# Order of the first loads and of the first TensorE work in an early-fusion transformer block

### Which function is being tuned?

```python
def reference(x, txt, ...):
    h = gelu(einsum('bnk,kd->bnd', unfold(x), weight) + bias)   # tokens of the images
    h = concatenate([h, txt], axis=1)                           # 4 + 128 tokens, 64 features
    h = h + attn(layernorm(h), Wq, Wk, Wv)                      # softmax over 132 keys
    h = h + ffn(layernorm(h), ...)                              # 4 heads x 4 experts, causal softmax, gates
    return h
```

### Which lines change?

On SyncE's queue the four text transfers go ahead of the upper half of the images; on ScalarE's queue the constants `kA` (with the identity for turning) go ahead of the other half. TensorE turns chunks 0 and 1 before the product with the images, which is now the function `tok_project`, and chunks 2 and 3 behind it; the turn of the tokens comes after all four. The token keys come after z and v of chunk 2, and the token z after z of chunk 3. ScalarE copies chunks 0 and 1 ahead of the Gelu and chunks 2 and 3 behind it, and VectorE scales chunk 3 ahead of the tokens' centring.

```diff
@@ block.sync
-            sp.dma_start(xs2[0:PH], x.rearrange("b c r w -> r (b c) w")).then_inc(s_x_in, 16)
             for q in range(CHUNKS):
                 rows = slice(q * CB, (q + 1) * CB)
                 sp.dma_start(text[:, rows, :], txt[rows, :, :].rearrange("b t d -> t b d")).then_inc(s_txt[q], 16)
+            sp.dma_start(xs2[0:PH], x.rearrange("b c r w -> r (b c) w")).then_inc(s_x_in, 16)
@@ block.scalar
             act.dma_start(k64[:], c64).then_inc(s_k64, 16)
+            act.dma_start(kA[:], ca).then_inc(s_ca, 16)
             act.dma_start(xs2[PH:P, :, 0:D - 1], x.rearrange("b c r w -> r (b c) w")[:, :, 1:D]).then_inc(s_x_in, 16)
-            act.dma_start(kA[:], ca).then_inc(s_ca, 16)
...
                 square1(c_)
+            turned(0, banks[0])
+            turned(1, banks[1])
             tok_gelu()
             act.dma_start(k128[:], c128).then_inc(s_cst, 16)
             act.dma_start(masks_f, masks).then_inc(s_mk, 16)
             act.activation(warm[:, 1:2], w("tok_b"), ACT.Exp)
-            turned(0, banks[0])
-            turned(1, banks[1])
+            turned(2, banks[2])
+            turned(3, banks[3])
             tok_out()
-            turned(2, banks[2])
             tok_square()
-            turned(3, banks[3])
@@ block.vector
             scale1(2)
+            scale1(3)
             dve.wait_ge(s_ka, KA.at("tok"))
             tok_center(tok[:], k_st, k_xc[:], "ns")
-            scale1(3)
@@ block.tensor
-            pe.wait_ge(s_x_in, 32)
-            pe.wait_ge(s_w_in, 16)
-            for i in range(PW2):
-                mm = pe.matmul(banks[7][0:D, 0:P], tokw_sb[:, i, :], xs2[:, :, 2 * i:2 * i + STEP * (NTOK - 1) + 1:STEP],
-                               start=(i == 0), stop=(i == PW2 - 1))
-            mm.then_inc(s_kp, 1)
             pe.wait_ge(s_ca, 16)
+
+            def tok_project():
+                pe.wait_ge(s_x_in, 32)
+                pe.wait_ge(s_w_in, 16)
+                for i in range(PW2):
+                    mm = pe.matmul(banks[7][0:D, 0:P], tokw_sb[:, i, :], xs2[:, :, 2 * i:2 * i + STEP * (NTOK - 1) + 1:STEP],
+                                   start=(i == 0), stop=(i == PW2 - 1))
+                mm.then_inc(s_kp, 1)
...
             turn_tokens(0, banks[0])
             turn_tokens(1, banks[1])
-            tok_turned()
+            tok_project()
             turn_tokens(2, banks[2])
             turn_tokens(3, banks[3])
+            tok_turned()
             make_z(0, banks[4])
             make_v(0, banks[5])
             make_z(1, banks[6])
             make_v(1, banks[0])
-            tok_keys()
             make_z(2, banks[1])
             make_v(2, banks[2])
+            tok_keys()
+            make_z(3, banks[3])
             tok_z()
-            make_z(3, banks[3])
             pe.wait_ge(s_zc, 1)
             make_v(3, banks[4])
```

### What did one profiled run look like?

How to read it: one execution, slowest core, us unless ns; L and a number is a source line. 1 busy time by engine, 2 the same in 40 slices (tenths; PEclk the granted TensorE clock), 3 DMA queues, 4 the chain that set the end, 5 groups by cost and what they waited for, 6 DMA issues and landing times.

```text
span 402.4 us, 8418 instructions
## 1 busy us (share of the span) xinstructions
PE 325.0 (81%) x2789; PEld 208.1 (52%) x2823; DVE 277.2 (69%) x740; ACT 196.4 (49%) x524; POOL 191.2 (48%) x269
## 2 busy tenths in 40 slices
PE   1678989876899899988989889898998979976330
PEld 1556767753565565655655556465555535544210
DVE  4826787646647955967895896787679586748643
ACT  1342666434555456555654645565555544544210
POOL 4440133348646353348338626733852762342651
PEclk9959999989999999999999999999999995989655
DMA  9630000233533432222322232232222212000000
GB/s 182 122 152 2 2 1 2 66 76 80 128 82 84 94 77 59 70 62 52 73 61 63 67 79 55 53 72 60 64 72 67 57 46 67 4 1 15 0 11 20
DMA packets 54492, 24.13 MB, mean 60 GB/s; under 512 B 31120, under 2 KB 53328, under 8 KB 54448
## 3 DMA queue, kind: packets, MB, share of 16 engines
q1 hardware_dynamic: 47472, 16.88, 18.6%
q0 software_dynamic: 2768, 3.72, 3.5%
q10 hardware_dynamic: 4208, 2.98, 2.8%
HBM read 4.59 MB, written 1.08 MB: 14 GB/s over the span
## 4 chain that ended last, share of the span: by engine, by line
PE 34%; DVE 23%; POOL 16%; issue 9%; ACT 8%; SPq 1%; DMA 1%; ACTq 1%; DVEq 0%; POOLq 0%
POOL arena L701 4%; POOL arena L710 4%; DVE mx L1311 4%; PE bank L1888 3%; PE bank L1862 3%; POOL parts L652 2%; ACT o_flat L979 2%; PE bank L1861 2%; PE bank L1719 2%; PE bank L1875 2%; DVE arena L1458 2%; PE bank L1769 2%; PE bank L1672 2%; PE bank L1773 1%; PE bank L1961 1%
## 5 line engine op out<-in xcount | busy, mean ns | idle before, releaser
L1311 DVE TENSOR_REDUCE mx<-bank 128x4 f32<-128x512 f32 (+1 forms) x96 | 63.4, 683 | 36.4 <-PE bank L1773 36.3
L979 ACT ACTIVATE o_flat<-bank 128x512 f32<-128x512 f32 x128 | 69.5, 591 | 24.9 <-PE bank L1862 24.9
L652 POOL TENSOR_TENSOR parts<-rest,parts 128x388 bf16<-128x388 f32 x32 | 29.5, 923 | 74.1 <-ACT parts L902 74.1
L1862 PE MATMUL bank<-qstack,kstack 99*128 99x512 bf16 x128 | 50.2, 392 | 3.3 <-issue 2.4
L1769 PE MATMUL bank<-masks_sb 128*128 128x512 bf16 x93 | 36.1, 388 | 10.6 <-DVE mx L1311 9.4
L898 ACT ACTIVATE parts<-bank 128x388 bf16<-128x388 f32 x32 | 15.8, 493 | 54.8 <-PE bank L1720 54.8
L1773 PEld LDWEIGHTS bank<-kstack,qstack 96*128 96x128 bf16 x512 | 30.9, 98 | 15.2 <-issue 1.3
L1861 PE MATMUL bank<-masks_sb 128*128 128x512 bf16 x97 | 38.4, 395 | 0.0
L1773 PE MATMUL bank<-kstack,qstack 96*128 96x128 bf16 (+1 forms) x512 | 37.8, 206 | 0.2
L1875 PE MATMUL bank<-o_flat,va 128*32 128x512 f32 x256 | 34.1, 605 | 3.7 <-ACT o_flat L979 3.1
L1888 PE MATMUL bank<-k,o_flat 128*128 128x84 f32 x256 | 36.7, 288 | 0.0
(11 more groups left out here) (313 smaller groups left out, 699.5 us busy)
## 6 DMA issues: line engine op xcount, KB each, us to landing
qstack<-parts SPq DMA_DIRECT2D x160, 64.0 KB, 2.3
kstack<-parts SPq DMA_DIRECT2D x160, 16.5 KB, 1.9
qstack<-parts POOLq DMA_DIRECT2D x32, 64.0 KB, 2.3
arena<-in_txt SPq DMA_DIRECT2D x4, 256.0 KB, 8.7
h1c<-arena SPq DMA_DIRECT2D x8, 124.0 KB
k<-in_c ACTq DMA_DIRECT2D x1, 922.5 KB, 4.6
out<-arena SPq DMA_DIRECT2D x6, 128.0 KB, 2.2
arena<-in_masks ACTq DMA_DIRECT2D x1, 646.0 KB, 5.8
```

Source lines behind the costliest of these rows:

```text
L652: pool.tensor_tensor(parts[b % BUFS][:, 2, :], rest[:], parts[b % BUFS][:, 1, :], ALU.subtract).then_inc(s_low, 1)
L979: act.activation(pT[:, n, :], banks[2 + n % 2][:, :], ACT.Exp).then_inc(s_ex, 1)
L1311: dve.tensor_reduce(dst, banks[k % 2][:, :].rearrange("p (a t) -> p a t", t=keys), axis=AX, op=ALU.max).then_inc(s_p1_free, 1)
L1862: pe.matmul(bank[:, :], kstack[b % STACKS][:, n, 0:MAIN], qstack[b % STACKS][:, n, :], start=False, stop=True).then_inc(s_p2, 1)
```

### How fast was the old version?

| | before |
|---|---|
| median of 3 runs | 400.88 us (400.45 to 402.19) |
| the profiled execution's own time, its span | 404.23 us, 402.4 us |
| TensorE (PE) matmul busy | 325.0 us, 81% |
| VectorE (DVE) busy | 277.2 us, 69% |
| ScalarE (ACT) busy | 196.4 us, 49% |
| GpSimd (POOL) busy | 191.2 us, 48% |
| transfers | 24.13 MB, mean 60 GB/s |

### What was predicted before the run?

The start was taken as a chain from text to first scores; these come at 33.5 us against 36.99, 3.5 us earlier, less 0.6 for the token chain. Predicted 398.0 us, 80% range 396.2 to 400.5.

### What happened to the run time?

Faster: a run takes 0.56% less time than it did.

| | before | after |
|---|---|---|
| median of 22 runs | 400.44 us | 398.73 us (396.71 to 404.55) |
| ratio | | 0.9944 (95% interval 0.9922 to 0.9966) |
| the profiled execution's own time, its span | 404.23 us, 402.4 us | 397.69 us, 395.8 us |

The change takes 0.56% off, about 2.2 us (0.0056 x 400.44).

The account below looks back on a forecast made before the run.

Parts of the forecast that it names:

- the clock's term: TensorE after the product: full clock level, eight value matmuls 0.89 us instead of 1.71, first values near 25.5 instead of 27.92.
- allowance of 0.6 for the token chain: Before the first scores: 0.6 us taken off, as the token chain begins later behind Gelu, table load and two copies on ScalarE.
- Text was to be worked on from 7.25 us: Start of the kernel: VectorE takes up the first text at 7.25 us instead of 11.17, 3.9 us earlier.
- VectorE, not the transfer, was to set the pace: Start of the kernel: 256 KB of text lands by about 5.5 us, so VectorE, free at 7.2, sets the start.
- Most of the 3.9 us that text comes earlier was to be spent on the product: TensorE: the product's 5.9 us stand in front of the last two turns, from 17.3 to 23.2 us.
- the 8.0 of the sum: From first values to first scores: 9.07 us fall to about 8.0, values 0.8 less, z of chunk 1 0.3 less.
- The rest of the kernel was to shift whole: After the first scores: a chain of engines that should shift whole with the scores' earlier start.

### Why was the prediction right, and which terms were off?

**The main cause of the gain** is that text reaches VectorE earlier: its first centring starts at 7.3 to 7.8 us in the four traces with text ahead, and at 11.2 to 12.7 in the three with images ahead. With the engines in their new order, and the granted clock at 1.00 from the first turn to the scores in both, the old order of loads gives 1.0057 of the time before and the new one 0.9944: 1.1%, about 4.5 us. The engines' new order by itself costs 0.6%. That the full clock alone, without early text, would give as much is not ruled out (the clock's term below). The gain passes to the end of the kernel almost whole: 2.41 us at the first scores in the traces, about 2.2 us in the time. From the first scores to the end the kernel took 361.0 to 361.6 us in four traces (the whole change twice, its engine order alone, its loads alone), whose first scores lay anywhere from 33.69 to 38.55 us.

The two queues were not swapped one at a time. That the texts carry it, and not `kA`, is read from the trace of before: `kA` had landed at 13.2 us (issued at 2.10, 11.1 us to landing), and the first turn, at 17.67, waited for VectorE's scaled chunk.

**The gain needs one more thing,** which the prediction did not see: the last chunk must not be scaled behind the tokens' centring. With the loads alone the kernel took 1.0008 of the time before, because VectorE waited 5.45 us for the token copy while the last chunk's power had been ready since 21.51 us. TensorE then stood idle for 2.81 us ahead of the last turn and came back at a granted clock of 0.50, so that the stretch from the first z to the scores took 10.02 us. With that scaling moved ahead, and TensorE and ScalarE left in their old order, it took 0.9943 of the time, as much gain as the whole change (0.9952 on the same chip), and the same stretch took 9.04 us. In the kernel before, that line cost nothing: the tokens were centred at 22.46 us, and the scaling at 24.35 us waited for GpSimd's power. That the line alone, with the old loads, gains nothing was read from this and not run. The first turn and that scaling in the trace of before:

```profile
17.67 0.63 PE L1625 MATMUL bank<-kA,o_flat 128*128 128x128 f32 x4 [1.39 <-DVE o_flat L1163]
24.35 0.69 DVE L1163 TENSOR_TENSOR o_flat<-o_flat,rstd 128x512 f32<-128x512 f32 x1 [1.39 <-POOL rstd L634]
```

**TensorE's two turns ahead of the product, the visible half of the change, show no gain.** The product runs at 18.13 us behind the turn instead of at 16.26, when the images land, with the old order and that one line; it ends at 24.04 us (23.21 in a second trace) instead of 22.15. The old order loses this lead again behind the product: the first z waits 0.67 us for ScalarE's copy, behind Gelu and a table load of 1.28 us. The Trainium skill, "ScalarE: Activation LUTs", section "What ACT_TABLE_LOAD costs", gives 1283 ns for the load and adds a drain of 1380 ns. The trace agrees with the load and leaves no room for such a drain: with the loads moved alone, 1.79 us pass from the end of Gelu (22.10 us) to the next activation (23.89), the 1.28 us of the load in them.

**Term by term.** The prediction put the first scores at 33.5 us, 34.1 with an allowance of 0.6 for the token chain, and the kernel at 398.0; measured were 34.58 by the same chain and 398.73 us.

- Text was to be worked on from 7.25 us; it was from 7.82. The small constants landed later behind the texts (TensorE's first matmul at 5.09 us, 3.80 before), so VectorE was free only at 7.8.
- VectorE, not the transfer, was to set the pace, and nearly did. Chunks 2 and 3 were waited for (0.19 and 0.26 us), chunk 3 being taken up at 14.42. So, with the 0.57 us of the late start, the second turn came at 17.08 and not 16.2, and the product ended at 24.04 and not 23.2. This 0.84 us is the largest miss.
- Most of the 3.9 us that text comes earlier was to be spent on the product, which now stands in front of the last two turns: right. Of 3.35 us at the first centring 0.82 are left at the first z.
- The clock was to give back the rest, as the product directly ahead of the turns would leave TensorE at its full level: right as a duration. From the first z to the scores 10.91 us became 9.32. These 1.59 us are two thirds of the 2.41 gained at the scores, and the granted clock is 1.00 throughout where it was 0.50 from 20 to 30 us. Nor is the dip that of one trace alone: over whole executions on one chip the granted clock averaged 0.940 before and 0.952 with the change (medians of 23 and 12), and 10 us at half the clock in 400 are worth 0.0125. Whether the clock is a cause of its own stays open: with it held up by idle matmuls in the kernel before, the ratio was 0.9962, with an interval (0.9918 to 1.0005) that holds both 1 and the whole change's 0.9944. For the full clock the product need not stand between the turns: with the old TensorE order and that one VectorE line, where the product stands directly ahead of all four turns, the same stretch took 9.04 us.
- The token chain, now later, was to cost 0.6 us: it cost under half of that. By the same chain of waits as the prediction's, from the first values to the scores it took 8.26 us (26.32 to 34.58) against the 8.0 of the sum, 0.26 us more.
- The rest of the kernel was to shift whole: right, by the four traces above.

Apart from the condition that it did not see, the mechanism came out as forecast. That the scores were missed by no more than 0.48 us (34.58 against 34.1) is in part luck. The first values started at 26.32 us and not 25.5, 0.82 us late, and the allowance for the token chain, 0.34 us too large, covered part of it.

### What carries over to other kernels?

When an input is sent earlier, follow each engine's own order from it to the first shared result: one instruction of the hurried stream that stands behind another stream's wait can take the whole gain, as the last chunk's scaling did here (1.0008 without that line, 0.9943 with it). Before reordering the busiest engine, try the loads and the small reorderings alone; here they gained as much as the whole change (0.9943 and 0.9952 on the same chip).

### What did the runs show of the hardware?

- The order within a queue moves more than the two transfers that swap. Behind the images, the four texts' issues lasted 9.27 us on SyncE's queue; ahead of them 3.98, while the images' own issue grew from 0.79 to 3.93. On ScalarE's queue the issue of `kA` took 4.83 us as the third and 0.60 as the second, so ScalarE's first table load started at 2.71 us instead of 6.96. The small constants, though, landed after 4.3 us instead of 3.0.
- The landing of the first text spread by 1.5 us between three traces with the same order of loads (first centring at 11.17, 12.21 and 12.68 us), which is over half of what this change gains.
